# A transformer layer on eight cores: output weight chunks copied to bf16 in DRAM, spare loads moved, input tile 5 normalised one step earlier

**Profiler page.** The page is one execution under the profiler, slowest core; times in us unless marked ns, Lnnn a source line. Parts: engine busy times, 40 slices in busy tenths (PEclk is TensorE's granted clock), DMA queues, the critical chain, the costliest instruction groups (busy, mean ns, idle before and its releaser), DMA issues.

```text
span 2010.9 us, 27487 instructions; the slowest of 8 cores (1989.1 to 2010.9 us)
## 1 busy us (share of the span) xinstructions
PE 1958.9 (97%) x9546; PEld 935.7 (47%) x9726; DVE 1242.8 (62%) x1620; ACT 438.4 (22%) x721; POOL 261.8 (13%) x500
## 2 busy tenths in 40 slices
PE   5999999999999999999989999999999999999998
PEld 4544445555545554444434444444444444444444
DVE  5726657777767766765656567665555555557564
ACT  3600124444434420111111111001112111111000
POOL 0210000000000011111111111112111112111110
PEclk9999999999999999999999999999999999999999
DMA  8999537677798989688988556778855555559873
GB/s 234 224 132 113 76 67 133 124 140 123 134 121 132 139 148 191 119 124 128 131 116 161 91 92 129 168 168 185 178 92 90 84 84 85 89 85 217 173 150 84
DMA packets 317526, 264.06 MB, mean 131 GB/s; under 512 B 244816, under 2 KB 244944, under 8 KB 314064
## 3 DMA queue, kind: packets, MB, share of 16 engines
q0 software_dynamic: 68736, 155.22, 48.8%
q1 hardware_dynamic: 248656, 107.08, 24.8%
HBM read 326.21 MB, written 40.89 MB: 183 GB/s over the span
## 4 chain that ended last, share of the span: by engine, by line
PE 92%; DMA 3%; SPq 2%; issue 1%; DVE 1%; ACT 0%; POOL 0%; DVEq 0%; ACTq 0%; POOLq 0%
PE psA L761 31%; PE psB L761 16%; PE psW L616 10%; PE psW L761 8%; PE psW L606 5%; PE psA L519 5%; PE psW L650 3%; PE psA L550 3%; PE psW L664 2%; PE psA L635 2%; PE psA L726 1%; PE psW L726 1%; DMA xt<-xkv 1%; PE psB L550 1%; SPq L1389 1%
## 5 line engine op out<-in xcount | busy, mean ns | idle before, releaser
L1171 DVE TENSOR_TENSOR psB<-m,psA 128x1024 f32<-128x1024 f32 x94 | 115.5, 1229 | 302.3 <-PE psA L761 302.3
L616 PE MATMUL psW<-h,wk 128*128 128x512 bf16 x993 | 226.9, 379 | 1.6
L761 PE MATMUL psA<-h,s 128*128 128x512 bf16 x972 | 222.8, 379 | 1.1
L761 PE MATMUL psB<-t,a 128*128 128x512 bf16 x798 | 187.1, 382 | 6.7 <-DVE psB L1171 5.8
L761 PE MATMUL psA<-h,a 128*128 128x512 bf16 x739 | 169.1, 379 | 0.7
L1306 ACT ACTIVATE p<-psA,stats 128x1280 bf16<-128x1280 f32 (+1 forms) x64 | 105.4, 1647 | 230.5 <-DVE stats L986 230.5
L616 PEld LDWEIGHTS psW<-h,wk 128*128 128x128 bf16 x1024 | 100.2, 98 | 117.6
L761 PEld LDWEIGHTS psA<-h,s 128*128 128x128 bf16 x992 | 97.1, 98 | 117.0
L1161 DVE TENSOR_TENSOR psW<-m,psA 128x512 f32<-128x512 f32 x94 | 65.4, 696 | 136.4 <-PE psA L761 134.3
L1362 ACT COPY m<-psW 128x512 f32<-128x512 f32 x94 | 55.0, 585 | 417.6 <-DVE r L1200 170.2
L761 PE MATMUL psW<-t,s 128*128 128x512 bf16 x551 | 132.8, 379 | 1.6 <-DVE psW L1161 1.1
(11 more groups left out here) (194 smaller groups left out, 2606.5 us busy)
## 6 DMA issues: line engine op xcount, KB each, us to landing
a<-wg_t POOLq DMA_DIRECT2D x124, 256.0 KB, 6.5
a<-wd_t POOLq DMA_DIRECT2D x96, 256.0 KB, 6.8
xt<-xkv SPq DMA_DIRECT2D x16, 1024.0 KB, 9.2
a<-wu_t POOLq DMA_DIRECT2D x64, 256.0 KB, 6.3
r<-x2t SPq DMA_DIRECT2D x16, 1024.0 KB, 6.0
xr<-xkv POOLq DMA_DIRECT2D x16, 512.0 KB, 8.0
x2t<-piece SPq DMA_DIRECT2D x128, 64.0 KB, 5.8
x2t<-r SPq DMA_DIRECT2D x8, 1024.0 KB, 10.5
```

The lines of the kernel that those rows point to most:

```text
L616: mm = pe.matmul(bank(k, b), sb["wk"][:, cc, :], h1[:, cc, c * 512:(c + 1) * 512], start=(cc == 0), stop=(cc == NKT - 1))
L761: mm = pe.matmul(bank(k, b), left[:, c, :], right(c), start=(c == 0 and not more), stop=(c == 7), skip_group_check=more)
L1171: dve.tensor_tensor(k.psB[:, :], twice, cross, AOP.add).then_inc(k.v_post, 1)
```

**Timings so far.**

| what | value |
|---|---|
| time, median of 3 runs | 2006.84 us (2004.45 to 2170.12) |
| the profiled execution: time, and its span on the slowest core (core 2) | 2012.51 us, 2010.9 us |
| spans of the cores | 1989.1 to 2010.9 us |
| TensorE busy | 1958.9 us, 97% |
| VectorE, ScalarE, GpSimd busy | 62%, 22%, 13% |
| chain of waits that ended last | PE 92%, DMA 3%, SyncE's queue 2% |
| DMA | software queue 155.22 MB, hardware queue 107.08 MB |
| TensorE waits for normalised tiles at the start | 22.9 us in 3 waits, the longest 16.9 |

**Reference program.**

```python
x = x + attn(layernorm(x), wq, wk, wv, wo)      # softmax(q k^T / sqrt(128), causal) v, then @ wo.T
h = layernorm(x)
x = x + (silu(h @ w_gate.T) * (h @ w_up.T)) @ w_down.T     # w_gate, w_up: 8192 x 2048
```

**Change tried.**

`woc` is a new DRAM tensor. Behind the 24 copies of query and key weights, GpSimd issues fourteen more that cast the output weight chunks 0 to 13 to bf16; in the heads the chunks are loaded from there. The two spare chunks (14, 15) and residual blocks 0 to 2 are loaded at the end of the V stage, after the load of the first query weights, and no longer in and after the heads. At the start, tile 5 is loaded when three of the four pieces of V weights have landed (it was four; tile 6 waits for four), and VectorE normalises tiles 5 and 6 ahead of the statistics of the tile that follows; ScalarE's order changes with it.

```diff
+    k.woc = nc.dram_tensor("woc", [14, 128, 1024], BF16)
@@ dve_program
-    stats(5)
-    for n in range(5, NKT):
+    for n in (5, 6):
+        stats(n)
+        norm(n)
+    stats(7)
+    for n in range(7, NKT):
         if n + 1 < NKT:
             stats(n + 1)
         norm(n)
@@ act_program
     for n in range(5, NKT):
-        if n + 1 < NKT:
+        if n < 7:
+            turn_copies(n)
             deviation(n + 1)
-        turn_copies(n)
+        else:
+            if n + 1 < NKT:
+                deviation(n + 1)
+            turn_copies(n)
         v_tile_copy(n - 1)
@@ sp_program
-        if n == 5:
-            sp.wait_ge(k.d_wva[3], 16)
+        if n in (5, 6):
+            sp.wait_ge(k.d_wva[n - 3], 16)
@@ pool_program
     weight_copies(0, COPIED)
+    for of in range(14):
+        pool.dma_start(out=k.woc[of, :, :], in_=k.woa[of, :, :]).then_inc(k.d_wocopy[of // 7], 16)
     pool.wait_ge(k.p_vs, 50)
     pool.dma_start(out=sb["wqf"][:, :, :], in_=k.wq[0, :, :, :]).then_inc(k.d_wqf, 16)
-    chunk_done(n_q(0, 1))
-    w_load(1, "wq", k.wq, k.wqc, k.d_wq)
...
+    pool.wait_ge(k.p_vs, 51)
+    for of in (14, 15):
+        pool.dma_start(out=sb["wot"][:, of - 14, :], in_=k.woa[of, :, :]).then_inc(k.d_wot, 16)
+    xr_load(0)
+    pool.wait_ge(k.p_vs, 55)
+    xr_load(1)
+    xr_load(2)
+    chunk_done(n_q(0, 1))
+    w_load(1, "wq", k.wq, k.wqc, k.d_wq)
     for h in range(NH - 1):
...
-            pool.dma_start(out=sb["v"][:, h - 1, 0:1024], in_=k.woa[h - 1, :, :]).then_inc(k.d_woa, 16)
+            pool.wait_ge(k.d_wocopy[(h - 1) // 7], 16 * 7)
+            pool.dma_start(out=sb["v"][:, h - 1, 0:1024], in_=k.woc[h - 1, :, :]).then_inc(k.d_woa, 16)
...
-        if h == 10:
-            xr_load(0)
-            for of in (14, 15):
-                pool.dma_start(out=sb["wot"][:, of - 14, :], in_=k.woa[of, :, :]).then_inc(k.d_wot, 16)
...
-    for j in (1, 2):
-        xr_load(j)
```

More of the change, by code:

```diff
@@ L367, in build_nc @@
         k.d_woa = sem("d_woa")
+        k.d_wocopy = sems("d_wocopy", 2)
         k.d_wob = sems("d_wob", 4)
```

**Estimate beforehand.** TensorE, busy 97%, was taken as the bound, so only its gaps count. Later queries (+9.5 or +6.5 us) less 5.5 in the heads gave +1 to +4 on 2006.84: 2010 us, between 1998 and 2019.

**After the run.** The kernel now needs 0.6% more time.

| | before | after |
|---|---|---|
| time, median of 6 runs each | 2008.06 us | 2017.32 us |
| ratio, after to before | | 1.006, 95% interval 1.0043 to 1.0077 |
| spans of the cores in the profiled execution | 1989.1 to 2010.9 us | 2006.3 to 2014.9 us |
| mean of those eight spans | 1997.8 us | 2010.8 us |

What follows compares the result with a forecast made beforehand.

Steps and rivals of the forecast that it cites:

- Direction: Whole kernel: slightly slower, well inside 2%; chances 0.01 faster by over 2%, 0.97 within 2%, 0.02 slower by over 2%.
- The rate of the copies: Software queue before the first query weights: fourteen new copies write 3.67 MB at 113 GB/s, taking 32.5 us.
- Where the copies begin: Software queue: the 24 older copies run out near 227 us, so the fourteen new ones end near 259 us.
- The base of the later start: First queries: they start 8 us later than the 255.07 us of the profiled core, when their weights arrive near 263.
- Tile 5: Input tile 5: TensorE's wait of 3.85 us and about 1.5 us of lower clock nearly all go, 5.3 us.
- the stall at the queries: Before the first queries: TensorE stands still some 13 us for the query weights, swallowing the gain at input tile 5.
- The lower clock after the stall: First query matmuls: 1.5 us more at the lower clock, on top of a start 8 us later, +9.5 us together.
- The heads: Attention heads: three waits for transposed probabilities vanish as loads move and output chunks are read at half the bytes, -5.5 us.
- The sum: Profiled core, whole span: +9.5 us, or +6.5 if copies start 3 us earlier, less 5.5, giving +1 to +4 us.
- The rival outcome: First queries: weights land by 250 us, no standstill, gains of 5.3 and 5.5 us kept, 1996 us; no separate chance given.

**Why the prediction had the direction right and the size wrong.**

The main cause is shown: fourteen new copies stand in GpSimd's transfer queue ahead of the weights that the first query matmuls need, and keep the transfer engines busy past the end of the V stage (the products with the V weights, which end at about 252 us). TensorE stands still for 14.3 to 17.9 us on every core, then runs 32 matmuls, of which the first are at the lower clock, in 8.6 to 10.0 us instead of 7.07. With the copies taken out the wait was gone and the kernel took 2003.89 us, 0.9975 of the kernel before (to 1.0001); with the copies alone in the kernel before the wait was there, 9.3 to 15.0 us, and the time 2012.62 us, ratio 1.0031 (1.0006 to 1.0056); with seven copies the wait was at most 0.6 us, with ten 4.6 to 8.4.

- **Direction.** Slightly slower was forecast, 2010 us where the kernel before then stood at 2006.84, within 1998 to 2019. Measured were 2017.32 against 2008.06: inside the range, but +9 us (by the ratio +12) and not +3.
- **The rate of the copies.** 32.5 us for fourteen at 113 GB/s were forecast; on the same core they took 266.2 - 233.8 = 32.4 us. Right.
- **Where the copies begin.** This step failed. The new copies follow 24 older ones (query and key weights), and the end of those was put at 227 us, from a share of the transfer engines that fell to 0.35 between 225 and 230. By issue and landing they ended at 106.2 + 122.7 = 228.9 in that very trace (a share is a mean over 16 engines, and some were still at it):

```profile
L1511 POOL DMA_DIRECT2D wqc<-wq_t x12: 486/486/490, 95.7 to 106.2; - x12
...
DMA to landing us min/median/max: 3.5/24.8/122.7
```

  And that end was taken over unmoved: in the changed kernel, though issued 3 us earlier, they ended at 233.8. The weights landed at 268.8, not near 263. Why the older copies end later with the change (on the mean of the cores 232.4 instead of 227.5, and 231.4 with the new copies out) is open; that wasn't tried.
- **The base of the later start.** This failed too. The forecast took 255.07 us, the query start of the profiled core, and got a start 8 us later. That core was one of three that started late (254.5 to 256.6), having waited 3.8 to 4.7 us at tile 5. The mean core started at 252.5, and at 268.6 after: 16.1 us later. Of the 8 us above the forecast, about 5.6 are the later landing and 2.6 the base.
- **Tile 5.** The wait of 3.85 us and the lower clock at this input tile, 5.3 us together, were to go, and the stall at the queries was to swallow the gain. They did go (16 matmuls in 3.61 us instead of 5.03), and the stall swallowed it. But only three cores had that wait in full, and a new one of 1.9 us appeared at tile 7 on all eight. With the copies out, where nothing hides it, the queries start at 251.3 to 253.0 us on all cores where they had started at 249.4 to 256.6: the mean gains 0.4 us.
- **The lower clock after the stall.** 1.5 us were forecast; 32 matmuls took 9.1 us on the mean core instead of 7.07, so 2.0.
- **The heads.** Three waits for transposed probabilities, 5.5 us, were to go, and on the profiled core they did. That is worth more there than 5.5 us: queries to output projection took 458.4 us before and, without the lower clock, 452.2 - 2.4 = 449.8. But only three cores had them, and the forecast subtracted them from a stall that all eight have. Nor is the reason that was given shown (loads of spare chunks and f32 output chunks in the heads): with the copies alone the spare chunks were still loaded there and no wait came, and with the query weights on SyncE's queue five cores waited 1.5 to 4.6 us at one stroke before any such load had been issued in the heads.
- **Luck on the forecast's own core.** The sum was made for core 2, +1 to +4 us, and its span went from 2010.9 to 2011.2, +0.3, but by other terms: the queries started 13.9 us later (8 forecast), queries to output projection took 6.3 us less (4 forecast, 5.5 less the 1.5 of lower clock), and the rest took 7.3 us less, 5.8 of it one wait for VectorE that didn't recur, for which the forecast had nothing.
- **The rival outcome** (the weights land by 250 us, 1996 us) is what the kernel without the copies came near to: 5.1 to 6.6 us from issue to landing, and 1998.16 us in its profiled execution, but 2003.89 in the median.

The time is that of the slowest core, and it moves otherwise than the mean core (spans in us, means over executions, the last row from a set of runs of its own):

| kernel | mean core | slowest core |
|---|---|---|
| before | 1995.7 | 2006.0 |
| before, with the copies alone | 2006.7 | 2011.8 |
| changed, without the copies | 1994.5 | 2000.5 |
| changed | 2010.9 | 2016.3 |

The change costs the mean core 15.2 us and the slowest 10.3, as the cores end closer together. Tile 5 and the moved loads, credited with 5.3 + 5.5 = 10.8 us when no stall hides them, gave the slowest core 5.6 and the mean core 1.2; on top of the copies they gave nothing, and the mean core was 4.2 us later with them than with the copies alone. The parts thus don't add up. A part of that is seen: with the copies alone the last one landed at 262.0 us on the mean core, in the changed kernel at 265.0. What makes the cores end closer together isn't shown.

Sending the query weights through SyncE's queue shortened the wait only to 9.2 to 10.3 us and brought no time back (2018.5 us): full transfer engines hold up a load on a second queue too. "The Trainium skill", page "DMA: Bandwidth & Descriptors", section "Queues, rings and completion order", says that each transfer engine takes turns between queues by whole packets of descriptors; by that rule a load on a second queue shares the engines with the backlog. The 20.1 us from issue to landing, where the weights took 26.4 behind the copies in GpSimd's queue, agree with the sharing; the turns by packets show in no view here.

**What to carry to other kernels.**

Background copies are free only as long as the next load that the critical engine needs still lands in time behind them, in the same queue or in another on the same transfer engines: compute their end from the last issue and its time to landing, not from a mean busy share, leave room for it to move, and size the copies to the slack (here seven fitted and ten did not). Take the base of a sum from all cores, since a stall that hits every core is not paid for by waits that only some of them had. When the metric is the slowest of several cores, forecast the mean core and the spread separately.

**What the runs showed of the hardware that was not expected.**

A load of 512 KB of bf16 through a hardware queue took 19.3 to 20.4 us to land while the software queue held a backlog, with the transfer engines at a share of 0.88 to 1.12 from 240 to 255 us, against 4.9 to 6.2 us for the cast load from f32 on idle engines. The casting copies from DRAM to DRAM wrote 110 to 116 GB/s a core with all eight cores at it (fourteen of 0.262 MB in 31.7 to 33.3 us), and the older ones, in pieces of 512 KB, ran at 113 GB/s too.
